# Softmax statistics of two quantised attentions: maxima from one score pass, sums from a second one with keys on partitions

**Profile.** One profiled execution on the slowest core, in us unless ns is written; L12 is line 12 of the kernel. 1 busy time (PEld: TensorE's weight loads), 2 busy tenths in 40 slices (PEclk: granted clock), 3 DMA queues, 4 the chain that ended last, 5 costly groups with the idle time before them and its releaser, 6 DMA issues. The chain is left out here.

```text
span 1045.9 us, 12396 instructions; the slowest of 8 cores (1030.4 to 1045.9 us)
## 1 busy us (share of the span) xinstructions
PE 735.4 (70%) x3996; PEld 413.9 (40%) x3996; DVE 606.2 (58%) x1206; ACT 522.4 (50%) x1509; POOL 192.7 (18%) x249
## 2 busy tenths in 40 slices
PE   6999465555551489898443331799998899868876
PEld 4555232222220134444221120456665556655754
DVE  3443279999999567776289995312534421441532
ACT  0111167777777667775079997210471710173250
POOL 1000134444443201010054432001001000100200
PEclk9999755555555579998755555699999999788997
DMA  9100000000000000000330000111105140400000
GB/s 235 42 1 1 0 0 1 0 1 1 1 1 0 1 1 1 1 1 1 92 129 1 1 1 0 37 63 44 36 1 162 60 133 1 142 1 1 0 1 13
DMA packets 10127, 31.60 MB, mean 30 GB/s; under 512 B 2768, under 2 KB 6384, under 8 KB 9296
## 3 DMA queue, kind: packets, MB, share of 16 engines
q1 hardware_dynamic: 9776, 29.34, 9.7%
q10 hardware_dynamic: 288, 1.48, 0.6%
HBM read 30.48 MB, written 0.33 MB: 29 GB/s over the span
## 5 line engine op out<-in xcount | busy, mean ns | idle before, releaser
L1467 DVE TENSOR_REDUCE max_all<-units 128x4 f32<-128x1024 f32 (+1 forms) x160 | 149.2, 933 | 5.4 <-PE units L1356 3.4
L1416 ACT ACTIVATE units<-units,l0s_statistics_bias,scalars 128x256 f32<-128x256 f32 x192 | 103.6, 548 | 14.5 <-DVE l0s_statistics_bias L1480 14.5
L1715 ACT ACTIVATE l0s_apply_E<-units,scalars 128x1024 f32<-128x1024 f32 x80 | 87.4, 1115 | 28.1 <-PE units L1637 28.0
L1135 PE MATMUL units<-l0s_wqkv_sb,project_turned 128*128 128x320 f32 (+1 forms) x288 | 96.1, 463 | 1.5 <-DVE project_turned L1013 1.5
L1356 PE MATMUL units<-arena,l0s_statistics_q_turned 32*128 32x256 bf16 x320 | 47.3, 399 | 65.8 <-ACT units L1416 65.0
L1416 ACT ACTIVATE units<-units,l0c_statistics_bias,scalars 128x120 f32<-128x120 f32 x192 | 82.2, 436 | 6.7 <-DVE l0c_statistics_bias L1480 6.6
L1288 POOL TENSOR_TENSOR s_statistics_differences<-s_statistics_differences 128x512 f32<-128x512 f32 x64 | 63.5, 992 | 115.9 <-ACT s_statistics_differences L1408 113.4
L1356 PE MATMUL units<-ctx_k_turned,l0c_statistics_q_turned 32*128 32x120 bf16 x320 | 26.3, 284 | 70.6 <-ACT units L1416 69.9
L1792 DVE TENSOR_SCALAR l0s_apply_E_int<-l0s_apply_E 128x1024 bf16<-128x1024 f32 x80 | 55.0, 689 | 29.3 <-ACT l0s_apply_E L1715 28.1
L1135 PEld LDWEIGHTS units<-l0s_wqkv_sb,project_turned 128*128 128x128 f32 (+1 forms) x288 | 46.7, 187 | 47.9 <-issue 40.3
L1151 ACT ACTIVATE arena<-units 128x960 f32<-128x960 f32 x16 | 15.5, 970 | 98.8 <-PE units L1135 98.8
(11 more groups left out here) (320 smaller groups left out, 1561.9 us busy)
## 6 DMA issues: line engine op xcount, KB each, us to landing
arena<-in_l0f_w SPq DMA_DIRECT2D x1, 3840.0 KB, 16.3
weights<-in_l1f_w SPq DMA_DIRECT2D x1, 3840.0 KB, 15.7
x_sb<-in_x SPq DMA_DIRECT2D x1, 1920.0 KB, 18.7
arena<-in_l0f_w SPq DMA_DIRECT2D x1, 1600.0 KB, 18.4
weights<-in_l1f_w SPq DMA_DIRECT2D x1, 1600.0 KB, 19.6
arena<-in_l_wo SPq DMA_DIRECT2D x1, 1600.0 KB, 7.8
l0s_wqkv_sb<-in_l0s_wqkv ACTq DMA_DIRECT2D x1, 1440.0 KB, 9.8
weights<-in_l1s_wo SPq DMA_DIRECT2D x1, 800.0 KB, 8.1
```

The costliest lines, as they stand in the source:

```text
L1135: last = nc.tensor.matmul(qkv(n)[:, part, :], norm.channels(i, k, t), w[0:ck, k, part * C:(part + 1) * C], start=k == 0, stop=k == 2)
L1416: last = nc.scalar.activation(part, part, ACT.Exp, bias=bias[:, (i * A_PAIRS + b) % 2, a, t:t + 1], scale=S[:, SCORE:SCORE + 1], accum_out ...
L1467: nc.vector.tensor_reduce(maxima, units(n), AX.X, ALU.max).then_inc(max_ready.sem, 1)
L1715: nc.scalar.activation(E[0:kk, n % BUFFERS], unit(n)[0:kk, :, 0:KT * N], ACT.Exp, scale=S[0:kk, SCORE:SCORE + 1]).then_inc(exp_ready.sem, 1)
```

**Starting point.**

| | before |
|---|---|
| time, median of 3 runs (lowest to highest) | 1043.31 us (1042.57 to 1046.79) |
| the profiled execution's own time | 1047.76 us |
| its span, slowest core (all 8 cores) | 1045.9 us (1030.4 to 1045.9) |
| mean granted TensorE clock, die 0 / die 1 | 0.778 / 0.775 |
| TensorE matmul busy | 735.4 us (70%) |
| VectorE busy | 606.2 us (58%) |
| ScalarE busy | 522.4 us (50%) |
| GpSimd busy | 192.7 us (18%) |

**Reference program.**

```python
B, N, C, H = 8, 256, 320, 20        # 120 context keys in the second attention
def fq_sym(x):                      # 8 bits, sign
    delta = max(max(abs(x)), 1e-8) / 127
    return clip(round(x / delta), -128, 127) * delta
def fq_zero(x):                     # 8 bits, from zero
    delta = max(max(x), 1e-8) / 255
    return clip(round(x / delta), 0, 255) * delta
def attention(x, ctx, Wq, Wk, Wv, Wo, bo, heads):      # head dimension 16
    q, k, v = fq_sym(x @ Wq), fq_sym(ctx @ Wk), fq_sym(ctx @ Wv)   # then split by heads
    w = softmax(einsum('bhnd,bhmd->bhnm', q, k) * 16 ** -0.5)
    out = einsum('bhnm,bhmd->bhnd', fq_zero(w), v)
    return out @ Wo + bo
...
x = x + attention(layer_norm(x), layer_norm(x), ...)   # 256 keys
x = x + attention(layer_norm(x), ctx, ...)             # 120 keys
x = x + geglu_ff(layer_norm(x), ...)
```

**Change tried.** The statistics stages are rewritten. TensorE makes the scores once as before, and VectorE only takes their negated maxima. GpSimd splits each maximum into three bf16 parts and puts them into spare columns of the integer q, next to which k has ones; TensorE turns these rows again. A second score product, 9 steps behind, has the keys on the partitions and subtracts the maximum within the product. ScalarE takes exp of it, one instruction for a unit (one head with two key tiles, or two heads with one), and TensorE adds the result up over the keys by float32 products with a column of ones, 32 output partitions for each head of four. The 20 rows of sums are copied, turned and copied once for each batch element. All integers but the first are made by GpSimd alone, and the maxima of the context's projections are taken in `l0s_apply` instead of `l0s_statistics`. The transposes have bf16 results and go through one PSUM bank.

```diff
+SCORE_LAG = 9
+SHIFT_TILES = [(0, 1), (2, 3), (4,)]
+E_UNITS = 8
...
+        scores_of = lambda n: G.psum[:, n % 2 * 1024:(n % 2 + 1) * 1024] \
             .rearrange("p (a t k) -> p a t k", a=2, t=HALVES)[:, :, :, 0:keys]
+        exp_bank = lambda m: G.psum[:, 2048 + m % 2 * 512:2048 + (m % 2 + 1) * 512]
+        sum_rows = G.psum[:, 3072:3072 + N]
+        turn_bank = G.psum[:, 3584:4096]
...
+        E = P.sb("E", [128, E_UNITS, 512])
+        ones = P.sb("ones", [128, QT, SLOT])
...
+            units = [[(h, k) for k in range(KT)] for h in range(HEADS)]
+            unit_step = [h // 2 for h in range(HEADS)]
+        else:
+            units = [[(4 * j + r, 0), (4 * j + 4 + r, 0)] for j in (0, 2) for r in range(PER_TILE)]
+            units += [[(4 * (QT - 1) + r, 0)] for r in range(PER_TILE)]
+            unit_step = list(range(8)) + [8, 8, 9, 9]
...
-                def add_halves(i, b):
-
-                    d = differences[:, (i * V_PAIRS + b) % 3].rearrange("p a t k -> p (a t) k")
-                    g.wait_ge(*exp_ready.at(i, b + 1))
-                    for level in (2, 4):
-                        n = keys // level
-                        if level == 4:
-                            g.wait_ge(*halves_added.at(i * V_PAIRS + b, 1))
-                        nc.gpsimd.tensor_tensor(d[:, :, 0:n], d[:, :, 0:n], d[:, :, n:2 * n], ALU.add) \
-                            .then_inc(halves_added.sem, 1)
...
+                def split_maxima(i, group):
+                    js = SHIFT_TILES[group]
+                    h0, h1 = js[0] * PER_TILE, (js[-1] + 1) * PER_TILE
+                    done = 4 * (i * len(SHIFT_TILES) + group)
+                    slots = G.q_int[:, i * HALVES * PADDED:(i + 1) * HALVES * PADDED] \
+                        .rearrange("p (t h s) -> p t h s", t=HALVES, s=SLOT)
+                    g.wait_ge(max_ready, i * PAIRS + h1 // 2)
+                    left = G.max_all[:, i * HALVES:(i + 1) * HALVES, h0:h1]
+                    for n in range(SHIFTS):
+                        last = nc.gpsimd.tensor_copy(slots[:, :, h0:h1, DH + n], left)
+                        if n < SHIFTS - 1:
+                            last.then_inc(split, 1)
+                            g.wait_ge(split, done + 2 * n + 1)
+                            rest = remainder[:, n, :, h0:h1]
+                            nc.gpsimd.tensor_tensor(rest, left, slots[:, :, h0:h1, DH + n], ALU.subtract) \
+                                .then_inc(split, 1)
+                            g.wait_ge(split, done + 2 * n + 2)
+                            left = rest
+                    last.then_inc(shifts_ready, 1)
...
+                def scores(n, t):
+                    i, p = divmod(n, PAIRS)
+                    for a in range(2):
+                        h = 2 * p + a
+                        j, r = h // PER_TILE, h % PER_TILE * SLOT
+                        last = nc.tensor.matmul(scores_of(n)[:, a, t, :],
+                                                q_turned[r:r + SLOT, i % 2, j, t * 128:(t + 1) * 128],
+                                                k_of(i, j, r, 0, keys), start=True, stop=True, tile_position=(r, 0))
...
+                def unit(i, u, n):
+                    h, k = units[u][n]
+                    j, r = h // PER_TILE, h % PER_TILE * SLOT
+                    return nc.tensor.matmul(exp_bank(i * U + u)[0:key_parts, n * N:(n + 1) * N],
+                                            k_of(i, j, r, k * 128, k * 128 + key_parts),
+                                            shifted[r:r + SLOT, i % 2, j, :], start=True, stop=True,
+                                            tile_position=(r, 0))
...
+                def sums(i, quad, half):
...
+                    pe.wait_ge(exp_ready, i * U + 4 * quad + 4)
+                    for u in range(4 * quad, 4 * quad + 4):
+                        h, _ = units[u][half]
+                        r = h % PER_TILE * SLOT
+                        last = nc.tensor.matmul(sum_rows[r:r + SLOT, :], ones[0:key_parts, h // PER_TILE, :],
+                                                E[0:key_parts, (i * U + u) % E_UNITS, half * N:(half + 1) * N],
+                                                start=(quad, half) == (0, 0),
+                                                stop=(quad, half) == (QUADS - 1, len(units[u]) - 1),
+                                                skip_group_check=True)
+                    if half == len(units[4 * quad]) - 1:
+                        last.then_inc(quads_summed, 1)
...
                     for t in range(HALVES):
+                        if n < STEPS:
+                            last = scores(n, t)
+                        if now and t < len(units[now[0][1]]):
+                            last_unit = unit(*now[0], t)
+                    if n < STEPS:
+                        last.then_inc(scores_ready, 1)
+                    if now:
+                        last_unit.then_inc(turned_scores, 1)
+                    for i, quad, half in sums_at.get(n, []):
+                        if half:
+                            sums(i, quad, half)
+                    for i, u in now[1:]:
+                        wait_unit(i, u)
+                        for t in range(len(units[u])):
+                            last = unit(i, u, t)
+                        last.then_inc(turned_scores, 1)
+                    for i, quad, half in sums_at.get(n, []):
+                        if not half:
+                            sums(i, quad, half)
+                    for i, kind, js in turns.get(n, []):
+                        turn_chunk(i, kind, js)
...
-                            d = differences[:, (i * V_PAIRS + b) % 3].rearrange("p a t k -> p (a t k)")
-                            nc.scalar.activation(d, d, ACT.Exp, scale=S[:, SCORE:SCORE + 1]) \
-                                .then_inc(exp_ready.sem, 1)
-                        else:
-                            b = before_a(p)
-                            act.wait_ge(*bias_ready.at(i, b + 1))
-                            for a in range(2):
-                                for t in range(HALVES):
-                                    part = units(n)[:, a, t, :]
-                                    last = nc.scalar.activation(part, part, ACT.Exp,
-                                                                bias=bias[:, (i * A_PAIRS + b) % 2, a, t:t + 1],
-                                                                scale=S[:, SCORE:SCORE + 1],
-                                                                accum_out=G.sum_all[:, i * HALVES + t, 2 * p + a:2 * p + a + 1])
-                            last.then_inc(rows_summed.sem, 1)
...
+                for n in range(TOTAL):
+                    for i, u in units_at.get(n, []):
+                        m, cols = i * U + u, len(units[u]) * N
+                        act.wait_ge(turned_scores, m + 1)
+                        if m >= E_UNITS:
+                            act.wait_ge(quads_summed, (m - E_UNITS) // 4 + 1)
+                        nc.scalar.activation(E[0:key_parts, m % E_UNITS, 0:cols], exp_bank(m)[0:key_parts, 0:cols],
+                                             ACT.Exp, scale=S[0:key_parts, SCORE:SCORE + 1]).then_inc(exp_ready, 1)
+                    if n - 1 in evacuated_at:
+                        i = evacuated_at[n - 1]
+                        act.wait_ge(quads_summed, (i + 1) * QUADS)
+                        if i >= 1:
+                            act.wait_ge(turn_filled, number[i - 1, "sums", ()] + 1)
+                        copy(summed_rows[:, :], sum_rows).then_inc(sums_read, 1)
+                    for i, kind, js in turns.get(n, []):
+                        if kind in ("shifted", "ctx"):
+                            act.wait_ge(turn_filled, number[i, kind, js] + 1)
+                            copy_chunk(turn_bank, i, kind, js, copy).then_inc(turn_read, 1)
...
-                        nc.vector.tensor_reduce(maxima, units(n), AX.X, ALU.max).then_inc(max_ready.sem, 1)
-                        v.wait_ge(*max_ready.at(i, p + 1))
-                        if on_vector[p]:
-                            b = before_v(p)
-                            over_keys = G.max_all[:, i * HALVES:(i + 1) * HALVES, 2 * p:2 * p + 2] \
-                                .rearrange("p t (h o) -> p h t o", o=1).broadcast_to([128, 2, HALVES, keys])
-                            nc.vector.tensor_tensor(differences[:, (i * V_PAIRS + b) % 3], units(n), over_keys,
-                                                    ALU.subtract).then_inc(difference_ready.sem, 1)
-                        else:
-                            b = i * A_PAIRS + before_a(p)
-                            if b >= 2:
-
-                                v.wait_ge(rows_summed.sem, b - 1)
-                            nc.vector.tensor_scalar(bias[:, b % 2], maxima, S[:, NEG_SCORE:NEG_SCORE + 1], None,
```

(125 more changed lines are left out.)

297 lines of the change are left out of this document (122 added, 175 removed).

**After the run.** The edit cost 3.6% of the run time.

The changed kernel takes 1080.28 us (1079.59 to 1149.7, median of 5) against 1046.62 us (1042.57 to 1048.0) for the kernel before in the same runs. The ratio is 1.036, 95% interval 1.0289 to 1.0431: slower by 3.6%.

The account below looks back on a forecast made before the run. TensorE would become the self stage's bound at full clock: eighty steps of 1.95 us, drain and start make 185 us, 34 less. With 3 us less in the cross stage and 5 from a warm clock, 1003 us, range 955 to 1060.

Parts of the forecast that it names:

- That VectorE and ScalarE would be relieved, to about 1.5 us a self step each: Self statistics: VectorE keeps maxima and copies, about 1.5 us a step instead of 2.6; ScalarE's exps and copies about 1.5 too.
- That the products with ones overlap in four column groups: Statistics steps, TensorE: four float32 products with ones overlap, about 0.7 us at full clock instead of 2.1 one after another.
- The strongest way to a slower kernel: Float32 products in different column groups don't overlap: self step 3.2 us, cross stage grows, near 1110 us; slower overall had 0.17.
- If the clock rises to full, as the load should make it.: Self statistics: TensorE, at half clock before, was expected to reach full clock under the load, giving about 1.95 us a step.
- The price of 1.95 us a step: Self step on TensorE at full clock: products with ones about 0.7 us, two score passes 0.7, transposes and context projections 0.5.
- 13 us of drain behind the last score: End of the self statistics: work left after the last score was counted at 13 us.
- the forecast of 185 us: Self statistics: eighty steps, 13 us of drain and the start make 185 us instead of 219, 34 us less.
- That the cross stage would save 3 us, held by GpSimd's chain at 1.4 us a step: Cross statistics: GpSimd's integers between two splits of the maxima hold a step near 1.4 us; with drain, 3 us less.
- 5 us from a warm clock in the stages behind: Stages behind the statistics: starting them with a warm clock gives about 5 us.

**Why the prediction was wrong.**

The prediction gave 1003 us, 955 to 1060, with faster at 0.77; measured were 1080.28 us against 1046.62 us. The main cause: the change made TensorE the bound of both statistics stages (busy 119 of 160 us in the cross stage, against 42 of 136 before, and 210 of 237 us in the self stage, against 107 of 224) and TensorE ran them at half clock, all of the cross stage and more than half of the self stage. The cross stretch went from 135.7 to 160.1 us on the slowest core, the self stretch from 224.1 to 236.8 us there (222.9 us by the median of the cores).

- **That VectorE and ScalarE would be relieved, to about 1.5 us a self step each.** Right. VectorE's busy time fell from 206 to 116 us in the self stage and from 109 to 66 us in the cross stage, ScalarE's from 159 to 123 us and from 111 to 70 us.
- **That the products with ones overlap in four column groups.** Right. The prediction counted 0.7 us for the four float32 products of a step at full clock, and 2.1 us if they ran one after another; they take 0.64 us. At half clock they take 1.08 us. The Trainium skill's page "TensorE: Matmul & The Clock Gate" says in its Part 3 that products in distinct column groups run at the same time, with a speedup of 2.38 for three. The trace agrees that they do: the four take 0.64 us. The strongest way to a slower kernel, which was no overlap, is not what happened.
- **"If the clock rises to full, as the load should make it."** This is the step that failed. The load did not make it. In the self stage of the slowest core TensorE was busy in every 2 us slice from 184 to 192 us, and at 0.50 in all of them; after 192.9 us the clock rose and fell in turns, mostly falling behind a wait of 1.45 us. In the cross stage it stayed at 0.50 from end to end. The same page of the Trainium skill says in Part 1 that "the default state is throttled, and activity releases the throttle". The runs agree in that added products raised the granted clock of both stages (core 1: 0.70 to 0.80 and 0.50 to 0.69); but TensorE, busy by the profile, was also left at 0.50, as above. The price of 1.95 us a step that the prediction put on full clock held: on the eight cores of the changed kernel the self steps took 1.9 to 2.1 us where the clock was full, and 2.4 to 2.7 us where it was half. The slowest core had 30 of 79 steps at full clock. A self step took 2.58 us before the change, so that at half clock the change gains next to nothing there. The prediction had no number for half clock.
- **13 us of drain behind the last score.** Mis-sized, and the second large term. From the last maximum to the reduction the slowest core took 41.4 us in the self stage, against 6.6 us before, and 17.8 us against 7.1 us in the cross stage. In the self stage 12 of the 32 products that project the context were left for this drain; they took 15 us of it, 2.49 us for two at half clock:

```profile
331.87 0.60 PE L1454 MATMUL units<-l0s_statistics_shifted,arena 32*128 32x256 bf16 x2
332.40 1.08 PE L1469 MATMUL units<-l0s_statistics_E,l0s_statistics_ones 128*32 128x256 f32 x8
333.42 0.60 PE L1454 MATMUL units<-l0s_statistics_shifted,arena 32*128 32x256 bf16 x2
333.95 2.49 PE L1405 MATMUL units<-l0c_wkv_sb,ctxT_sb 96*120 96x320 f32 x4
```

  This is the timeline of TensorE on core 0 of the changed kernel: VectorE has no maxima left to take here, and TensorE no first scores to make. With the order of two engines changed, as told in the next item, six of the eight cores had full clock in this drain, and it took 24.8 us, still nearly twice the forecast. Against the kernel before, the self stage of the slowest core took 7.3 us less ahead of the first maximum, 14.8 us less from the first to the last, and 34.8 us more behind it. Against the forecast of 185 us, its 236.8 us are 33 us more in the steps, 28 us more in the drain and 9 us less at the start.
- **What shows that the clock is the cause.** With only the order of two engines changed, so that TensorE waits less and does the same work, the self stretch fell from 222.9 to 188.8 us and the kernel to 1039.03 us, 1% faster than before the change (0.9899, 0.9842 to 0.9956). On the core looked at, 39 us went: TensorE idled 6 us less and was busy 33 us less with the same 1600 products, as the clock went from 0.70 to 0.87. With these orders and useless products added in the cross stage, cross steps took 2.0 us at half and 1.29 us at full clock in one execution, useless products included. In the changed kernel, without such products, the last sixty took 1.66 us each at half clock, and before the change a step took 1.42 us (112.3 us for 79). So at full clock the new cross step is the faster one, and at half clock the slower one.
- **That the cross stage would save 3 us, held by GpSimd's chain at 1.4 us a step.** Wrong: it lost 25 us. Putting that stage alone back gave 1059.47 us and its 25 us returned. GpSimd's chain was there, with a wait of 1.4 us in each batch element, but with GpSimd's and ScalarE's order changed, which closes it, the stretch was only 7.5 us shorter. TensorE's work at half clock is what the stage pays for: with the products with ones in bf16 the stretch fell from 160.3 to 145.2 us. Of the 24.4 us lost on the slowest core 10.7 are drain.
- **5 us from a warm clock in the stages behind.** Wrong. The stages behind the cross statistics took 395.7 us against 394.2 us by the median; the cross statistics ended at 0.50 as before.

What stays open: why the clock of the cross stage doesn't rise by itself. With both orders changed TensorE still waited 1.3 us in each batch element for a copy by ScalarE, and no run took this wait away with the work the same; nor was the kind of the products varied with their number. Only added work raised this clock, to about 0.7.

**What to carry to other kernels.**

Before moving work to TensorE, price it at the clock that the stage has now, and not at the one that it ought to get: here that alone decides between 1.8 us and 2.4 us a self step, where the old kernel took 2.6 us, and whether a cross step is faster or slower than the old 1.42 us. A short wait on the engine that bounds can cost several times itself (6 us less idle time came with 33 us less busy time for the same products), so look first for waits that an order on another engine makes, such as a copy queued behind exps that nobody needs yet. Count what a longer pipeline leaves behind the last item, and keep side work out of it.

**What the runs showed of the hardware.**

- TensorE was busy in every 2 us slice from 184 to 192 us and was granted half clock all the while. Adding 320 useless products of 128 rows raised the cross stage's mean from 0.50 to between 0.64 and 0.70 by core, and taking work away (products with ones in bf16) lowered the self stage's from between 0.62 and 0.71 to 0.51.
- Four float32 products with 32 output partitions each, 256 columns, take 1.08 us at half clock and 0.64 us at full clock together, where two of 320 columns and 120 output partitions take 2.49 us at half clock.
- GpSimd did nothing for 12.6 us at the start of the cross stage, with no releaser in the profile, while the weights of the next stages came in at 253 and 323 GB/s in the two slices of 10 us there; before the change it was 11.1 us at the same place. Before, the first maximum waited for it, 16.3 us into the stretch; in the changed kernel the first came after 6.1 us, and 10.8 us passed between the fifth and the sixth. Why GpSimd stands still there is not shown. This is the wait on core 2 of the changed kernel:

```profile
POOL l0c_statistics_k_scaled L1314 <- issue: 12.6, 1, 12.6
```
